# Attention's table of places laid out anew, wider transposes of the maxima's parts, and the last inner tile of the second feed-forward taken last

## The edit

The table of places and the lists of the opening and of the closing are laid out anew: the same steps, most of them a few units earlier or later, and in the opening the pieces of the projections ("qk", "v"), the terms of the turning ("turn", "sum") and the maxima ("max") stand one by one in an order of their own; stack 0 stands behind the second store there. The bfloat16 parts of the maxima move into one tensor with the mask "late", so that each "mrow" transposes 128 columns beginning at its own 12; the columns behind these give rows that nothing reads. In the second feed-forward's first sequence the first two output tiles take inner tiles 0 to 9 first, and inner tile 10 of both comes after that. The diff, with most of the table's lines left out:

```diff
--- before.py
+++ after.py
@@ -164,13 +164,14 @@
             [("raw", [P, 6 * C], F32)],
             [("aw", [P, 2, NK, 8 * NA], F32R), ("raw_aw", [P, NK, 8 * NA], F32), ("ak_rest", [P, NK * 8 * NA], F32),
              ("av_mask", [8 * NA, P], F32), ("ak_mask", [P, 8], F32), ("gating", [P, 1], F32)])
-        (self.w_dn,), (self.w_proj, self.yT, self.v, self.o_cols, self.late, self.top, self.top_neg, self.top_rest,
-                       self.top_parts) = space(
+        (self.w_dn,), (self.w_proj, self.yT, self.v, self.o_cols, self.parts_late, self.top, self.top_neg,
+                       self.top_rest) = space(
             "outer", 2 * NJ * C,
             [("down", [P, NJ, 2, C], F32R)],
             [("proj", [P, 2, NK, C], F32R), ("yT", [P, 2, NK, T], F32R), ("v", [P, NT, H, HD + 1], F32), ("o_cols", [P, T], F32),
-             ("late", [P, T], BF16), ("top", [P, 2, NT, GH], F32), ("top_neg", [P, NT, GH], F32),
-             ("top_rest", [P, NT, GH], F32), ("top_parts", [P, NT, 3, GH], BF16)])
+             ("parts_late", [P, NT * 3 * GH + T], BF16), ("top", [P, 2, NT, GH], F32), ("top_neg", [P, NT, GH], F32),
+             ("top_rest", [P, NT, GH], F32)])
+        self.late = self.parts_late[:, NT * 3 * GH:]
         self.top_rows = top_rows[0:3 * GH, :], top_rows[32:32 + 3 * GH, :]
         self.xa = sb("xa", [P, NT, C])
         self.xT = sb("xT", [P, 2, NK, T], F32R)
@@ -345,14 +346,16 @@
     def up(self, pe, b, j):
         self.half_tile(pe, b, j, 1, self.up_bank(b, j), self.s_prod, self.s_up, self.s_up_lo)
 
-    def down(self, pe, b, t, first):
+    def down(self, pe, b, t, first, inner=range(NJ)):
         inter, w_dn = self.sh.inter, self.sh.w_dn
-        if t >= 2:
+        if 0 not in inner:
+            pass
+        elif t >= 2:
             pe.wait_ge(self.s_sign, b * TILES + NJ + t - 1)
         elif not first:
             pe.wait_ge(self.s_sign, (b - 1) * TILES + NJ + t + 3)
         out = self.sh.ps[:, DOWN + t % 2, :]
-        for j in range(NJ):
+        for j in inner:
             m = rows(j)
             if t == 0 and (j == 0 or j >= NJ - 3):
                 pe.wait_ge(self.s_inter, b * NJ + max(j, NJ - 4) + 1)
@@ -361,7 +364,8 @@
             for part in (HI, LO):
                 mm = pe.matmul(out, inter[0:m, j, t * P:(t + 1) * P], w_dn[0:m, j, part, :],
                                start=(j == 0 and part == HI), stop=(j == NJ - 1 and part == LO))
-        mm.then_inc(self.s_down, 1)
+        if NJ - 1 in inner:
+            mm.then_inc(self.s_down, 1)
 
 
 
@@ -488,7 +492,13 @@
         for t in range(NT):
             if ahead:
                 self.transpose_x(pe, b + 1, t)
-            self.down(pe, b, t, first)
+            if first and self.second and t < 2:
+                self.down(pe, b, t, first, range(NJ - 1))
+                if t == 1:
+                    for early in range(2):
+                        self.down(pe, b, early, first, range(NJ - 1, NJ))
+            else:
+                self.down(pe, b, t, first)
 
     def inner_act(self, act, b, between=None, last=True):
         for j in range(NJ):
@@ -544,61 +554,61 @@
 
 
...
-    ("load", 9, {(): (-9, 5)}),
-    ("stats", 8, {(0,): (-8, 2), (1,): (-8, 7), (2,): (-8, 8), (3,): (-8, 9)}),
-    ("rstd", 8, {(0,): (-7, 0), (1,): (-7, 0), (2,): (-7, 1), (3,): (-7, 3)}),
...
+    ("load", 9, {(): (-10, 8)}),
+    ("stats", 8, {(0,): (-8, 3), (1,): (-8, 6), (2,): (-8, 8), (3,): (-8, 10)}),
+    ("rstd", 8, {(0,): (-7, 0), (1,): (-7, 0), (2,): (-7, 1), (3,): (-7, 4)}),
...
-    ("sum", 8, {(0, 0): (-5, 6), (0, 1): (-4, 7), (1, 0): (-3, 4), (1, 1): (-2, 5), (2, 0): (-1, 4), (2, 1): (-1, 10),
-        (3, 0): (2, 2), (3, 1): (2, 5)}),
-    ("hi", 8, {(0,): (-4, 9), (1,): (-2, 9), (2,): (0, 9), (3,): (2, 9)}),
...
+    ("sum", 8, {(0, 0): (-5, 5), (0, 1): (-4, 2), (1, 0): (-3, 6), (1, 1): (-2, 0), (2, 0): (-1, 8), (2, 1): (-1, 10),
+        (3, 0): (2, 2), (3, 1): (2, 3)}),
+    ("hi", 8, {(0,): (-4, 9), (1,): (-2, 9), (2,): (0, 10), (3,): (2, 9)}),
...
-    ("low", 8, {(0,): (-3, 0), (1,): (-1, 1), (2,): (1, 3), (3,): (3, 1)}),
+    ("low", 8, {(0,): (-4, 10), (1,): (-1, 1), (2,): (1, 2), (3,): (3, 1)}),
...
-    ("vcopy", 7, {(0,): (-1, 5), (1,): (0, 4), (2,): (0, 8), (3,): (1, 2)}),
-    ("stack", 0, {(0,): (-3, 3), (1,): (-2, 3), (2,): (-1, 2), (3,): (1, 0), (4,): (1, 7), (5,): (1, 9), (6,): (3, 3),
-        (7,): (4, 6)}),
-    ("neg", 8, {(0,): (-2, 10), (1,): (0, 0), (2,): (0, 10), (3,): (2, 1), (4,): (3, 1), (5,): (4, 0), (6,): (5, 0),
-        (7,): (6, 3)}),
...
+    ("vcopy", 7, {(0,): (-1, 6), (1,): (0, 4), (2,): (0, 10), (3,): (1, 2)}),
+    ("stack", 0, {(0,): (-3, 5), (1,): (-2, 4), (2,): (-1, 5), (3,): (1, 2), (4,): (1, 7), (5,): (2, 0), (6,): (3, 3),
+        (7,): (4, 8)}),
+    ("neg", 8, {(0,): (-1, 2), (1,): (0, 1), (2,): (1, 2), (3,): (2, 2), (4,): (3, 2), (5,): (4, 2), (6,): (5, 2),
+        (7,): (6, 0)}),
...
-    ("toprow", 9, {(0,): (-1, 5), (1,): (1, 4), (2,): (1, 4), (3,): (2, 9), (4,): (3, 4), (5,): (4, 8), (6,): (5, 8),
-        (7,): (6, 4)}),
...
+    ("toprow", 9, {(0,): (-1, 5), (1,): (1, 4), (2,): (1, 4), (3,): (2, 0), (4,): (3, 3), (5,): (4, 8), (6,): (5, 9),
+        (7,): (6, 6)}),
...
-    ("resload", 9, {(0,): (9, 2), (1,): (9, 5), (2,): (10, 10), (3,): (11, 10)}),
...
+    ("resload", 9, {(0,): (9, 3), (1,): (9, 8), (2,): (11, 1), (3,): (12, 8)}),
...
@@ -649,49 +659,45 @@
 
 def opening():
 
-
-
-
-
-
     return [
-        ("constants",), ("lastsign",), ("fx", 0), ("lasttrunc",), ("fx", 1), ("lastcast",), ("fx", 2), ("fx", 3), ("cut_aw",), *pieces("qk", 0, 0), *turn(0, 0), *pieces("qk", 0, 1), *turn(0, 1),
-        ("fdown", 0), ("hi", 0), ("rest", 0), ("mid", 0), ("low", 0), ("stack", 0), ("fout", 0), ("fstore", 0), ("fres", 2),
-        ("fdown", 1), ("fout", 1), ("fstore", 1), ("fres", 3), ("stack", 1), *pieces("qk", 1, 0), *pieces("qk", 1, 1),
-        *turn(1, 0), *turn(1, 1), ("fdown", 2), ("fout", 2), ("fstore", 2), ("ones",), ("fdown", 3), ("masks",), ("fout", 3),
-        ("fstore", 3),
-        *pieces("qk", 2, 0), ("ak",), *maxima(0, 0, 1, 2), ("av",), *maxima(0, 3, 4), ("ascore", 0),
-        ("asub", 0), *maxima(0, 5, 6), ("hi", 1), ("rest", 1), ("v", 0, 0), ("v", 0, 1), *maxima(0, 7), ("mid", 1), ("low", 1),
-        ("stack", 2), ("aexp", 0), ("v", 0, 2), ("v", 0, 3), *maxima(0, 8), ("vcopy", 0), *maxima(0, 9, 10), ("neg", 0), *turn(2, 0),
-        ("anorm", 0), *pieces("qk", 2, 1), *maxima(1, 0), ("mrow", 0), ("toprow", 0), *turn(2, 1), *maxima(1, 1, 2), ("amix", 0),
-        *maxima(1, 3), ("ascore", 1), ("asub", 1), *maxima(1, 4, 5), ("aout", 0), ("v", 1, 0), ("v", 1, 1), *maxima(1, 6, 7, 8),
+        ("constants",), ("lastsign",), ("fx", 0), ("lasttrunc",), ("fx", 1), ("lastcast",), ("qk", 0, 0, 0), ("fx", 2), ("fx", 3),
+        ("qk", 0, 0, 1), ("qk", 0, 0, 2), ("turn", 0, 0, 0), ("qk", 0, 0, 3), ("qk", 0, 1, 0), ("turn", 0, 0, 1), ("cut_aw",),
+        ("sum", 0, 0), ("turn", 0, 0, 2), ("qk", 0, 1, 1), ("qk", 0, 1, 2), ("qk", 0, 1, 3), ("turn", 0, 1, 0), ("turn", 0, 1, 1),
+        ("turn", 0, 1, 2), ("fdown", 0), ("hi", 0), ("rest", 0), ("mid", 0), ("low", 0), ("fout", 0), ("fstore", 0), ("fout", 1),
+        ("fres", 2), ("fstore", 1), ("fdown", 1), ("sum", 0, 1), ("stack", 0), ("fres", 3), ("qk", 1, 0, 0), ("qk", 1, 0, 1),
+        ("stack", 1), ("qk", 1, 0, 2), ("qk", 1, 0, 3), ("qk", 1, 1, 0), ("qk", 1, 1, 1), ("qk", 1, 1, 2), ("turn", 1, 0, 0),
+        ("qk", 1, 1, 3), ("turn", 1, 0, 1), ("turn", 1, 0, 2), ("sum", 1, 0), ("turn", 1, 1, 0), ("turn", 1, 1, 1),
+        ("turn", 1, 1, 2), ("fdown", 2), ("fstore", 2), ("fstore", 3), ("ones",), ("fout", 2), ("fdown", 3), ("fout", 3),
+        ("qk", 2, 0, 0), ("masks",), ("qk", 2, 0, 1), ("av",), ("sum", 1, 1), ("qk", 2, 0, 2), ("qk", 2, 0, 3), ("ak",),
+        ("max", 0, 0), ("max", 0, 1), ("max", 0, 2), ("max", 0, 3), ("max", 0, 4), ("hi", 1), ("ascore", 0), ("max", 0, 5),
+        ("max", 0, 6), ("v", 0, 0), ("mid", 1), ("rest", 1), ("max", 0, 7), ("v", 0, 1), ("stack", 2), ("qk", 2, 1, 0),
+        ("asub", 0), ("low", 1), ("v", 0, 2), ("v", 0, 3), ("max", 0, 8), ("vcopy", 0), ("aexp", 0), ("max", 0, 9), ("max", 0, 10),
+        ("turn", 2, 0, 0), ("neg", 0), ("turn", 2, 0, 1), ("turn", 2, 0, 2), ("anorm", 0), ("sum", 2, 0), ("qk", 2, 1, 1),
+        ("qk", 2, 1, 2), ("turn", 2, 1, 0), ("sum", 2, 1), ("max", 1, 0), ("qk", 2, 1, 3), ("mrow", 0), ("turn", 2, 1, 1),
+        ("turn", 2, 1, 2), ("max", 1, 1), ("max", 1, 2), ("toprow", 0), ("max", 1, 3), ("amix", 0), ("ascore", 1), ("asub", 1),
+        ("max", 1, 4), ("v", 1, 0), ("max", 1, 5), ("v", 1, 1), ("aout", 0), ("max", 1, 6), ("max", 1, 7), ("max", 1, 8),
     ]
 
 
 def closing():
 
-
-
-
-
-
-    inner, cut = [], 3
-    for j in range(EARLY_TILES, NJ):
-        inner += [("fgate", j), ("fsilu", j), ("fup", j), ("fmul", j), ("fsign", j)]
-        if j == EARLY_TILES:
-            inner += [("fcut", 10)]
```

(83 more changed lines are left out.)

## What the kernel has to compute

```python
# layernorm(x) is (x - mean) / sqrt(var + 1e-5); x is 4 x 512 x 512, float32
def ffn(x, w_gate, w_up, w_down):                 # inner width 1376
    xf = x / 128.0
    inter = silu(xf @ w_gate.T) * (xf @ w_up.T)
    inter_q = trunc(clip(inter * 128.0, -128, 127)).astype(int8)
    down = inter_q.astype(float32) @ w_down.T
    return trunc(clip(down * 128.0, -128, 127)).astype(int8)

def attention(x, w_attn, w_proj, adapter_wte, gating):
    q, k, v = split_heads(x @ w_attn.T)           # 32 heads of 16
    q, k = rope(q), rope(k)
    y = softmax(causal(q @ k.T / sqrt(16))) @ v
    ak, av = adapter rows of adapter_wte @ w_attn.T
    y = y + gating * softmax(q @ ak.T / sqrt(512)) @ av
    return merge_heads(y) @ w_proj.T

x = x + 0.5 * ffn(layernorm(x))
x = x + attention(layernorm(x))
x = x + 0.5 * ffn(layernorm(x))
```

## Where the time went without the edit

| | before |
|---|---|
| time, median of 3 runs | 1253.95 us (1249.46 to 1257.16) |
| time of the profiled execution | 1259.51 us |
| span of the profiled execution | 1257.4 us |
| TensorE busy (PE) | 1195.7 us, 95% of the span |
| VectorE busy (DVE) | 852.6 us, 68% |
| ScalarE busy (ACT) | 558.5 us, 44% |
| GpSimd busy (POOL) | 309.0 us, 25% |
| mean granted clock of TensorE | 0.979 of full speed |

### One profiled run, no edit

One profiled execution on the slowest core, in us unless ns is written; L12 is line 12 of the kernel. 1 busy time (PEld: TensorE's weight loads), 2 busy tenths in 40 slices (PEclk: granted clock), 3 DMA queues, 4 the chain that ended last, 5 costly groups with the idle time before them and its releaser, 6 DMA issues.

```text
span 1257.4 us, 20016 instructions
## 1 busy us (share of the span) xinstructions
PE 1195.7 (95%) x6780; PEld 861.3 (69%) x6780; DVE 852.6 (68%) x2152; ACT 558.5 (44%) x967; POOL 309.0 (25%) x458
## 2 busy tenths in 40 slices
PE   6999999999897989999999999999899899999997
PEld 5878888888684545556655565654468788888886
DVE  4765655557657888898889889886544655565444
ACT  4533323323311565665565556556653333233332
POOL 4710000002311244533343434346325100000000
PEclk9999999999887898999999999999999999999999
DMA  5502011041031112122212221235023220200101
GB/s 198 165 27 84 1 51 50 0 151 51 7 102 65 55 60 69 53 90 84 78 53 90 81 78 54 86 115 175 18 82 111 78 68 1 101 0 10 58 1 51
DMA packets 55196, 86.41 MB, mean 69 GB/s; under 512 B 6659, under 2 KB 27779, under 8 KB 55107
## 3 DMA queue, kind: packets, MB, share of 16 engines
q1 hardware_dynamic: 54819, 84.76, 20.2%
q10 hardware_dynamic: 288, 0.52, 0.1%
HBM read 47.12 MB, written 12.58 MB: 47 GB/s over the span
## 4 chain that ended last, share of the span: by engine, by line
PE 77%; DVE 12%; issue 4%; ACT 3%; DMA 2%; POOL 2%; SPq 1%; ACTq 0%; DVEq 0%; POOLq 0%
PE all_ps L362 12%; PE all_ps L337 11%; PE all_ps L338 11%; PE all_ps L339 11%; PE all_ps L1117 5%; PE all_ps L946 5%; PE all_ps L1077 4%; PE all_ps L1102 4%; PE all_ps L947 4%; PE all_ps L948 4%; DVE all_ps L1497 3%; SPq L916 1%; PE all_ps L1125 1%; PE all_ps L1063 1%; DVE small_prod L450 1%
## 5 line engine op out<-in xcount | busy, mean ns | idle before, releaser
L337 PE MATMUL all_ps<-all_xT,weights_gate_up 128*128 128x512 f32 (+1 forms) x704 | 277.3, 394 | 0.9 <-DVE all_xT L430 0.9
L339 PE MATMUL all_ps<-all_xT,weights_gate_up 128*128 128x512 f32 (+1 forms) x704 | 276.3, 392 | 0.0
L338 PE MATMUL all_ps<-all_xT,weights_gate_up 128*128 128x512 f32 (+1 forms) x704 | 276.1, 392 | 0.0
L1497 DVE CUSTOM_DVE_ANT_0 all_ps<-all_ps,outer_late 128x384 f32<-128x384 f32 (+3 forms) x512 | 241.5, 510 | 41.4 <-PE all_ps L1077 40.0
L1281 ACT ACTIVATE inner_probs<-all_ps 128x512 f32<-128x512 f32 (+1 forms) x352 | 187.5, 557 | 143.0 <-PE all_ps L1102 138.4
L362 PE MATMUL all_ps<-outer_down,inner_inter 128*128 128x512 f32 (+1 forms) x704 | 167.7, 394 | 3.4 <-ACT inner_inter L398 3.4
L450 DVE SCALAR_TENSOR_TENSOR small_prod<-small_sign,small_prod 128x512 f32<-128x512 bf16 (+1 forms) x120 | 92.9, 774 | 96.9 <-ACT small_sign L393 64.8
L337 PEld LDWEIGHTS all_ps<-all_xT,weights_gate_up 128*128 128x128 f32 (+1 forms) x704 | 131.9, 187 | 32.7 <-issue 3.1
L338 PEld LDWEIGHTS all_ps<-all_xT,weights_gate_up 128*128 128x128 f32 (+1 forms) x704 | 131.8, 187 | 29.8
L339 PEld LDWEIGHTS all_ps<-all_xT,weights_gate_up 128*128 128x128 f32 (+1 forms) x704 | 131.5, 187 | 29.8
L362 PEld LDWEIGHTS all_ps<-outer_down,inner_inter 128*128 128x128 f32 (+1 forms) x704 | 130.4, 188 | 30.4 <-ACT inner_inter L398 3.8
(11 more groups left out here) (133 smaller groups left out, 1684.4 us busy)
## 6 DMA issues: line engine op xcount, KB each, us to landing
weights_stacks<-weights_parts SPq DMA_DIRECT2D x384, 64.0 KB
staging_raw<-in_w_gate_up SPq DMA_DIRECT2D x17, 512.0 KB, 3.7
h<-all_res SPq DMA_DIRECT2D x32, 256.0 KB, 2.1
all_xa<-h SPq DMA_DIRECT2D x8, 1024.0 KB, 5.8
all_res<-h SPq DMA_DIRECT2D x32, 256.0 KB, 2.7
staging_raw<-in_w_downT SPq DMA_DIRECT2D x20, 256.0 KB, 3.3
all_res<-in_x SPq DMA_DIRECT2D x16, 256.0 KB, 3.5
out_y<-all_res SPq DMA_DIRECT2D x16, 256.0 KB, 2.1
```

Of the source, the lines that this page charges most:

```text
L337: pe.matmul(out, hi, xT[:, HI, k, :], start=(k == 0), stop=False)
L338: pe.matmul(out, hi, xT[:, LO, k, :], start=False, stop=False)
L339: mm = pe.matmul(out, lo, xT[:, HI, k, :], start=False, stop=(k == NK - 1))
L1497: ins = dve.tensor_tensor_reduce(scores, scores, late[:, T - m:T], 1.0, -3e38, ALU.add, ALU.max, top[:, g % 2, t, h:h + 1])
```

## On the chip

The kernel now needs 1.4% less time.

The kernel after takes 1236.8 us (median of 4 runs, 1234.38 to 1238.86) against 1254.3 us (4 runs): ratio 0.9864, 95% interval 0.9828 to 0.9900. The profiled execution has a span of 1235.1 us. The two profiled spans differ by 22.3 us, more than the medians' 17.5 us. About 2 us of it stands before 366 us, where the end of the first feed-forward's last output tile lies anywhere from 363.6 to 366.7 us in the profiled executions of this study, also in two whose instructions are the same up to there (366.4 and 364.0 us). Besides, the profiled execution of the kernel before, 1259.51 us, is the longest of all its executions on record; the others took 1245.99 to 1258.71 us.

A forecast was written before the change was run, and what follows sets the result against it. The prediction took the kernel to be bound by TensorE, busy for 95% of the span. Its terms, 7.5 + 1 + 3.4 + 2 = about 14 us, taken from 1254 us gave 1240 us, range 1226 to 1256.

The forecast's parts named there:

- The opening's term: Opening of attention: projection pieces and turning terms between the first maxima give TensorE work; 7.5 us from waiting and clock.
- The waiting given back: Opening of attention: TensorE waits less while VectorE reduces the maxima; 3 to 4 us.
- The clock part: Opening of attention: less work at TensorE's low clock, about as much as the 3 to 4 us of waiting.
- The last inner tile: Second feed-forward, 980 to 1000 us: ten inner tiles of two output tiles go ahead of the last cast's wait; 3.4 us.
- The middle of the table: Middle of the table of places: the new places give 1 us net.
- The wide transposes: Transposes of the maxima's parts: if the 2.7 us TensorE stood before them is the narrow shape's cost, about 2 us goes.
- The rival, the stack behind the second store: Opening: first stack's transfers behind the second store delay the first maxima, clock falls further; 1267 us, chance of slower 0.11.

## Review

### Why the prediction was right, and where its sum was not

The time was forecast at 1240 us and came out at 1236.8 us, against 1254.3 us before. The direction and the size were right; of the four terms the last inner tile's is right as given, the opening's is near in size for half of its reason, the table's was too small, and that of the transposes had the wrong reason. That the sum of 14 us came near the measured 17.5 us is partly luck: the opening was put 1.5 us too high and the table 3.5 us too low.

**The main cause is TensorE's granted clock, above all in the opening of attention: about 5 of the 17.5 us.** It is the largest single part, but not most of the gain; the rest comes from the other parts of the change, told below. With the wide transposes and the last inner tile taken last, the kernel took 1249.13 us; with the new opening beside them it took 1243.13 us, the largest single step. In 50 us of that stretch TensorE idles 9.3 us with the old opening and 9.5 us with the new one, but the clock takes 8.6 us of full-speed time instead of 13.7, and the opening is 4.9 us shorter (79.5 and not 84.4 us). These are two profiled executions, but the clocks of all of them agree: span times (1 - mean granted clock), an estimate of what the low clock takes, is 21.1 us on average in the ten executions with the old opening and 16.4 us in the four with the new one, 4.7 of the 6.2 us between the mean times (1249.04 and 1242.83 us). For the whole change the same estimate falls from 21.4 us (38 executions of the kernel before) to 16.4 us (4 of the kernel after).

That the clock is a cause, and not only a companion of the new order, is shown with the old order: 20 matmuls that compute nothing of use, put into the waits for VectorE's maxima, brought the opening to 78.7 us and the kernel to 1243.94 us. All ten executions of that kernel had a mean clock of 0.985 to 0.990, and the ten of its nearest neighbour on the same chip, without these matmuls and with one step of the opening moved, 0.979 to 0.982 and a median of 1250.63 us. In the profiled execution of the kernel after, less of it stands in the opening: in the 50 us from 363 us the clock takes 10.3 us, where it took 13.7 us in the 50 us from 365 us of the kernel before, and the opening is 81.4 us where it was 85.1. Low stretches near 479, 848, 889 and 923 us of before, 8.5 us in all, have no counterpart after it; single executions cannot tell how much of that is the change and how much chance.

**The opening's term: 7.5 us forecast, half of it waiting given back and half clock.** The waiting given back is the step that failed: over the span the waits for the maxima grew, from 13.4 to 14.2 us with the new opening alone and from 13.0 to 15.8 us with the whole change. The clock part was larger than forecast (5.1 us in the profiled executions, for 3 to 4), so the term came out at 6.0 us in the medians.

**The last inner tile: 3.4 us forecast.** Measured 3.7 us between the medians with and without it (1252.84 and 1249.13 us), and 3.0 us against before in the segment of the output tiles (85.5 to 82.5 us). The wait went, and the 184.1 us after it did not change.

**The middle of the table: 1 us forecast.** This term was mis-sized. With the new table, and the old opening and closing, the kernel took 1244.65 us, 4.5 us less than without it (4 and 10 runs). A sequence of attention takes 125.6 us where it took 127.3 to 127.9; the wait for the causal selection is 2.7 us where it was 6.7. The forecast had named that wait and given it no share. The clock has no part in this gain: with the new table, the low clock took 23.9 us on average by the estimate above, and 21.1 us without it.

**The wide transposes: 2 us forecast, from the 2.7 us of idle time in front of them.** The reason was wrong, and that the medians came out 1.8 us apart is luck: with the transposes alone made wide, the 2.7 us stayed. They fell to 1.7 us only with the new table. What the width gives is about 0.1 us at each change between narrow and wide stationary operands, 10 of the 58 in a sequence; with the transposes alone made wide the kernel took 1252.84 us, ratio 0.9984 with an interval from 0.9963 to 1.0005, so this part is not shown by the time, only by the spacing of the instructions. The Trainium skill says that changing the tiling mode of the array drains TensorE ("TensorEngine Tiling (Array Packing)", Key Properties). A drain would fit the spacing, 0.26 and 0.32 us around a narrow group and 0.17 and 0.22 us around a wide one, but no run here shows that 12 columns are another mode, or that it is a drain that costs the time. No width between 17 and 80 was run, so where the border lies stays open.

**What is left.** The parts were run alone or one on another, and sum to 1.8 + 3.7 + 6.0 + 4.5 = 16 us of 17.5 in the medians, for the transposes, the last inner tile, the opening and the table; the new closing was not run alone, and the 1.5 us left for it lies inside the intervals. The stretch from the fifth transposed output of the last sequence to the second feed-forward's output tiles is 99.8 us with the new closing and 100.9 us with the new table alone. Which of the steps in the new opening keeps the clock up is open too: the adapter values' matmuls moved ahead of the keys' alone gave 1250.63 us and an opening of 83.0 us, no difference in time that the runs can tell.

**The rival, the stack behind the second store,** did not come: the waits of TensorE show no transfer of a stack in front of the first maxima, and the opening is shorter.

### What to carry to other kernels

Here a wait of TensorE could cost twice, once for itself and once for the work at the low clock behind it: count the second part in the windows' clock column before sizing what a new order can give. Take the size of it from the clocks of many executions, since the low stretches come and go between executions of one kernel. If real work cannot be moved into a wait, matmuls into a bank that is overwritten anyway are a cheap test, and here nearly as good as the reordering. An idle stretch without a visible releaser in front of an odd-shaped instruction is not proof that the shape costs it: change the shape alone and look whether the stretch stays.

### What the runs showed of the hardware

The granted clock fell to its lower level while TensorE was fully busy: in the run with the wide transposes and the last inner tile taken last, the adapter keys' 48 matmuls of 10 columns started 0.11 us apart and then 0.21 us apart from 371.6 us on, with no idle time before them.

```profile
371.38 0.25 PE L957 MATMUL all_ps<-staging_aw,weights_qkv 128*128 128x10 f32 x1
371.50 0.27 PE L958 MATMUL all_ps<-staging_aw,weights_qkv 128*128 128x10 f32 x1
371.62 0.36 PE L956 MATMUL all_ps<-staging_aw,weights_qkv 128*128 128x10 f32 x1
371.84 0.35 PE L957 MATMUL all_ps<-staging_aw,weights_qkv 128*128 128x10 f32 x1
```

The time of one and the same kernel followed its clock: of 19 executions of the kernel before, the shortest (1245.99 us) had 0.988 of it and the longest (1258.71 us) 0.979. Read in windows of 1 us, each low stretch of the eight profiled executions, but for those cut off by the end of the span, cost about 1.7, 3.4, 5.1, 6.8 or 8.5 us of full-speed time. The Trainium skill describes a clock set by how busy the array has been ("TensorE: Matmul & The Clock Gate", Part 1); the run with 20 useless matmuls agrees, with 8.6 us less lost to the clock, and the row of a fully busy window (10.00 us of 10.00 at 0.83) shows that the profile's busy column alone does not tell which way it will go.
